# Neighbour sums over normalised rows, with the folded weights applied to each sum

### What is the reference?

```python
z = layernorm(x)
mask = (adj > 0)
agg = mask @ z / maximum(deg, 1)              # deg: row sums of mask
out = concat([z @ W_self + b_self, agg @ W_nb + b_nb], -1) @ W_comb + b_comb
x = x + relu(out)
xf = layernorm(x)
logits = xf @ Wg + bg                         # top 2 of 8 experts, softmax of the two scores
h = gelu(xf @ W1[e] + b1[e]); y = h @ W2[e] + b2[e]
x = x + sum over the two experts of weight * y
```

### Which lines change?

The neighbours are now summed over the normalised rows themselves (`z_hi` and `z_lo` are the two f16 parts of the normalised row). In the main stage each tile's sum is divided by its degree, split into two f16 parts, and transposed together with the tile's own normalised row (eight 128x128 transposes); both are multiplied by the folded weights, twelve products of 256 columns into one bank. The set-up has no per-tile products, transposes or evacuations. The splitting is shared among ScalarE, VectorE and GpSimd. The scales of the folded weights are computed behind the masks of the first two tiles. `adj` is read in runs of 4 KB where it was 1 KB, eight transfers of 256 KB per tile, all from SyncE's queue; x is loaded from SyncE's and ScalarE's queues.

```diff
-
-    adj_v = adj.rearrange("(q k c e) (a n) -> k e q a c n", q=G, k=NG, c=Q, e=B, a=16)
+    adj_v = adj.rearrange("(b k r e) (g j) -> k e g r b j", b=G, k=NG, r=Q, e=B, g=G)
...
+        XCUT = (0, 1, 2, 4, NG)
+
+        def load_x(eng, i, quadrants):
+
+
+            a, b = XCUT[i:i + 2]
+            for g in quadrants:
+                eng.dma_start(x_sb[Q * g:Q * g + Q, B * a:B * b, :].rearrange("p (k e) d -> p k (e d)", e=B),
+                              x_v[g, a:b].rearrange("k c n -> c k n")).then_inc(s_x[i], 16)
...
-            def load_x(k, s):
-                for g in range(G):
-                    sp.dma_start(x_sb[Q * g:Q * g + Q, B * k:B * k + B, :].rearrange("p e d -> p (e d)"),
-                                 x_v[g, k]).then_inc(s, 16)
...
-            for k in range(NG):
-                load_x(k, s_x[min(k, 3)])
-
+            for i in range(len(XCUT) - 1):
+                load_x(sp, i, (0, 1))
...
             def load_adj(t, u, known):
                 for h in range(2):
                     s = 2 * (u % 2) + h
                     if known is None or known >= 2:
                         sp.wait_ge((s_mD, s_mA)[h], t - 1)
-                    for i in range(2):
+                    for g in range(G):
                         if known is not None:
-                            src = adj_v[t // B, t % B, 2 * h + i]
+                            src = adj_v[t // B, t % B, g]
                         else:
-                            src = adj_v[bass.ds(kreg[0], 1), u, 2 * h + i].rearrange("o a c n -> (o a) c n")
-                        sp.dma_start(stage[:, s, i, :], src).then_inc(s_adj[s], 16)
+                            src = adj_v[bass.ds(kreg[0], 1), u, g].rearrange("o r b j -> (o r) b j")
+                        sp.dma_start(stage[Q * g:Q * g + Q, s], src[:, 2 * h:2 * h + 2, :]).then_inc(s_adj[s], 16)
...
             def setup_step(t, u, known):
-                if known == 2:
...
-                pool.wait_ge(s_hi, t + 1)
-                apart(pool)
-                gp.tensor_tensor(hl[:, u % 4, D:2 * D], xh[:, u % 2, :], hl[:, u % 4, 0:D], ALU.subtract).then_inc(s_lo, 1)
+                if u % B != 1:
+                    hi_made(pool, t, u, known)
+                    apart(pool)
+                    gp.tensor_tensor(flat(z_lo, t), xh[:, u % 4, :], z_row(t), ALU.subtract).then_inc(s_loP, 1)
...
+            for i in range(len(XCUT) - 1):
+                load_x(act, i, (2, 3))
...
                 if live(known, 0):
-                    if known is None or known >= 2:
-                        act.wait_ge(s_lo, t - 1)
+                    if known is None or known >= 4:
+                        lo_made(act, t, u, known, 4)
                     act.wait_ge(s_nb, div(t, u, known, 0, B) + 1)
-                    sc.activation(xh[:, u % 2, :], flat(x_sb, t), ACT.Identity, bias=nbx[:, at(t)],
-                                  scale=rs[:, 0, at(t)]).then_inc(s_xh, 1)
-                    if known is None or known >= 4:
-                        act.wait_ge(s_tp, t - 3)
-                    act.wait_ge(s_xh, t + 1)
-                    sc.copy(hl[:, u % 4, 0:D], xh[:, u % 2, :]).then_inc(s_hi, 1)
-                if live(known, 2):
-                    act.wait_ge(s_tp, t - 1)
-                    if known is None or known >= 6:
-                        act.wait_ge(s_zp, t - 5)
-                    sc.copy(xT[:, (u - 2) % 4, :], tp16[(u - 2) % 2]).then_inc(s_xT, 1)
-
-                if known in AHEAD:
-                    i = AHEAD.index(known)
-                    masks(i, i, i)
-
-            AHEAD = (NT - 2, NT)
+                    sc.activation(xh[:, u % 4, :], flat(x_sb, t), ACT.Identity, bias=nbx[:, at(t)],
+                                  scale=rs[:, at(t)]).then_inc(s_xh, 1)
+                if u % 2 == 1 and live(known, 1):
+                    act.wait_ge(s_xh, t)
+                    apart(act)
+                    sc.copy(z_row(t - 1), xh[:, (u - 1) % 4, :]).then_inc(s_hiA, 1)
...
-                sc.activation(mask_v[u % 2][1], stage_v[s], ACT.Sigmoid, bias=m100[:, 0:1], scale=200.0,
+                sc.activation(mask[:, u % 2, 2:4, :], stage[:, s], ACT.Sigmoid, bias=m100[:, 0:1], scale=200.0,
...
-            steps(act, setup_step, 2, NT + 4, tail=2)
+            steps(act, setup_step, 2, NT)
+            for t in range(2):
+                masks(t, t, t)
+            act.wait_ge(s_scw, 1)
+            for w in range(KT):
+                sc.activation(wf[:, 0, w, :], fold[w][:, :], ACT.Copy, scale=scw[:, 0:1]).then_inc(s_wfh, 1)
...
             def main_step(t, u, known):
+                if live(known, AGG):
+                    j, r = t - AGG, (u - AGG) % 4
+                    act.wait_ge(s_dg, 2 * j + 2)
+                    sc.activation(row16[:, at(j), 0:D].rearrange("p o d -> p (o d)"), acc[r % 2][:, 0:D], ACT.Copy, scale=rdeg[:, r:r + 1]).then_inc(s_agh, 1)
...
+                if live(known, AGG):
+                    act.wait_ge(s_atp, j + 1)
+                    if known is None or known - AGG >= 1:
+                        act.wait_ge(s_zp, j)
+                    apart(act)
+                    sc.copy(aT[:, :], etp16[0]).then_inc(s_aev, 1)
...
                     act.wait_ge(s_tp2, t - LOGIT + 1)
-                    if known is None or known - LOGIT >= 4:
-                        act.wait_ge(s_lgp, t - LOGIT - 3)
-                    sc.copy(xT[:, (u - LOGIT) % 4, :], tps[(u - LOGIT) % 2][:, :]).then_inc(s_xT2, 1)
+                    if known is None or known - LOGIT >= 1:
+                        act.wait_ge(s_lgp, t - LOGIT)
+                    apart(act)
+                    sc.copy(xT[:, :], tp2[:, :]).then_inc(s_xT2, 1)
...
-            dve.wait_ge(s_idt, 4)
-            for w in range(2):
-                for t in range(KT):
-                    v.tensor_scalar(bbig[:, w, t, :], ones[:, :], bcol[:, w, t:t + 1], None, ALU.mult).then_inc(s_bb, 1)
...
-            v.tensor_reduce(fmx[:, 1:2], wg_f[:, :, :].rearrange("p t n -> p (t n)"), AX.X, ALU.max, apply_absolute_value=True).then_inc(s_fmx, 1)
...
-            for t in range(KT):
-                dve.wait_ge(s_fold, t + 1)
-                v.tensor_reduce(fmx[:, 2 * t:2 * t + 1], fold[t][:, :], AX.X, ALU.max, apply_absolute_value=True).then_inc(s_fmx, 1)
-            dve.wait_ge(s_cp, 1)
-            v.tensor_tensor(const_bc[:, :], cbank[:, 0:D], const_bc[:, :], ALU.add).then_inc(s_cb, 1)
             stats_b(1)
             stats_b(2)
-            dve.wait_ge(s_fmr, 1)
-            ch = Chain(dve, s_fch, 0)
...
-            powers(ch, fp2[:, :], fin[:, :], fmr[:, 0:2])
...
-                if live(known, 5):
-                    b_ = zbank[(u - 5) % 4]
-                    dve.wait_ge(s_zp, t - 4)
-                    v.tensor_scalar(z_hi[:, at(t - 5), 0:D].rearrange("p o d -> p (o d)"), b_[:, D:2 * D],
-                                    2.0 ** -19, None, ALU.mult).then_inc(s_zhi, 1)
-                    v.scalar_tensor_tensor(self_sb[:, at(t - 5), 0:D].rearrange("p o d -> p (o d)"), b_[:, 0:D],
-                                           scw[:, 2:3], const_bc[:, :], ALU.mult, ALU.add)
-                    dve.wait_ge(s_zhi, t - 4)
-                    v.scalar_tensor_tensor(flat(z_lo, t - 5), b_[:, D:2 * D], 2.0 ** -19,
-                                           z_hi[:, at(t - 5), 0:D].rearrange("p o d -> p (o d)"),
-                                           ALU.mult, ALU.subtract).then_inc(s_zlo, 1)
...
+                if u % 2 == 1:
+                    dve.wait_ge(s_xh, t + 1)
+                    v.tensor_copy(z_row(t), xh[:, u % 4, :]).then_inc(s_hiD, 1)
+                if u % B == 2:
+                    hi_made(dve, t - 1, u - 1, None if known is None else known - 1)
+                    apart(dve)
+                    v.tensor_tensor(flat(z_lo, t - 1), xh[:, (u - 1) % 4, :], z_row(t - 1), ALU.subtract).then_inc(s_loD, 1)
...
-                dve.wait_ge(s_adj[s], 32 * (div(t, u, known, 0, 2) + 1))
...
-                v.tensor_scalar(mask_v[u % 2][0], stage_v[s], 0.0, None, ALU.is_gt, saturate=False).then_inc(s_mD, 1)
+                v.tensor_scalar(mask[:, u % 2, 0:2, :], stage[:, s], 0.0, None, ALU.is_gt, saturate=False).then_inc(s_mD, 1)
...
+            steps(dve, setup_step, 2, NT, tail=3)
+            for t in range(2):
+                masks(t, t, t)
+                mask_transpose(t, t, t)
+
+
+            v.tensor_reduce(fmx[:, 1:2], wg_f[:, :, :].rearrange("p t n -> p (t n)"), AX.X, ALU.max, apply_absolute_value=True).then_inc(s_fmx, 1)
+            for t in range(KT):
...
+            dve.wait_ge(s_cp, 1)
+            v.tensor_tensor(const_bc[:, :], cbank[:, 0:D], const_bc[:, :], ALU.add).then_inc(s_cb, 1)
+            dve.wait_ge(s_fmr, 1)
+            ch = Chain(dve, s_fch, 0)
+            ch(v.tensor_tensor(fmr[:, 0:1], fmr[:, 0:1], fmr[:, 2:3], ALU.max))
+            powers(ch, fp2[:, :], fin[:, :], fmr[:, 0:2])
```

(174 more changed lines are left out.)

130 lines of the change are left out of this document (63 added, 67 removed).

### What does the profiler show before the change?

How to read it: one execution, slowest core, us unless ns; L and a number is a source line. 1 busy time by engine, 2 the same in 40 slices (tenths; PEclk the granted TensorE clock), 3 DMA queues, 4 the chain that set the end, 5 groups by cost and what they waited for, 6 DMA issues and landing times.

```text
span 604.8 us, 14419 instructions
## 1 busy us (share of the span) xinstructions
PE 474.4 (78%) x4216; PEld 388.2 (64%) x4217; DVE 430.2 (71%) x1209; ACT 244.7 (40%) x365; POOL 259.7 (43%) x290
## 2 busy tenths in 40 slices
PE   2489989776986969949779499675999999999800
PEld 2334558665875858838668388564878889778600
DVE  2579895656777677677786697865667667789817
ACT  1379961323333143242333331314555556555401
POOL 2245430111311446234143352465766666566633
PEclk9879999897996988969979889795999999999965
DMA  9980069999997999999999999175566545865387
GB/s 226 234 175 1 1 141 221 239 253 244 311 342 166 269 272 298 261 236 252 249 245 257 241 245 258 65 229 174 176 211 217 153 140 154 305 221 150 98 274 244
DMA packets 93030, 127.75 MB, mean 211 GB/s; under 512 B 9143, under 2 KB 75836, under 8 KB 91840
## 3 DMA queue, kind: packets, MB, share of 16 engines
q1 hardware_dynamic: 80112, 99.23, 67.5%
q0 software_dynamic: 9936, 24.77, 12.4%
q10 hardware_dynamic: 2944, 3.29, 2.1%
HBM read 98.29 MB, written 32.63 MB: 216 GB/s over the span
## 4 chain that ended last, share of the span: by engine, by line
PE 25%; issue 24%; DMA 21%; DVE 15%; POOL 5%; ACT 4%; SPq 4%; DVEq 1%; ACTq 1%; POOLq 0%
DMA stage<-in_adj_dram 16%; PE bank L1141 9%; PE bank L1156 7%; SPq L365 3%; PE bank L1128 3%; PE bank L1048 3%; DVE x_sb L990 2%; DVE mask L766 2%; POOL dispatched L468 2%; DMA bg_bc<-in_L_ffn_bg_dram 2%; PE bank L1060 1%; DMA pair_out<-rows,enum 1%; PE bank L1061 1%; ACT mask L581 1%; POOL rs L495 1%
## 5 line engine op out<-in xcount | busy, mean ns | idle before, releaser
L1060 PE MATMUL bank<-z_flat,maskT 128*128 128x257 f16 x1024 | 246.9, 287 | 41.8 <-DVE tsum L796 20.9
L1061 PE MATMUL bank<-z_lo,maskT 128*128 128x256 f16 x1024 | 246.4, 286 | 0.0
L1060 PEld LDWEIGHTS bank<-z_flat,maskT 128*128 128x128 fp8e4 x1024 | 105.2, 103 | 60.0 <-issue 43.2
L581 ACT ACTIVATE mask<-stage,m 128x2048 fp8e4<-128x2048 int32 x32 | 64.1, 2003 | 179.3 <-DMA stage<-in_adj_dram 179.3
L515 POOL DMA_INDIRECT pair_out<-rows,enum x92 | 96.7, 1051 | 51.2 <-issue 50.3
L1061 PEld LDWEIGHTS bank<-z_lo,maskT 128*128 128x128 fp8e4 x1024 | 105.0, 103 | 16.1
L468 POOL DMA_INDIRECT dispatched<-rows,slot x64 | 73.3, 1146 | 24.5 <-issue 17.1
L495 POOL TENSOR_TENSOR rs<-ve,mhalf 128x1 f32<-128x1 f32 x32 | 21.0, 656 | 141.8 <-DVE ve L816 91.6
L624 ACT ACTIVATE stage<-bank,b1c,sc 128x256 f32<-128x256 f32 x92 | 51.9, 564 | 63.6 <-PE bank L1141 39.5
L1141 PE MATMUL bank<-stage,w 128*128 128x256 f16 x552 | 70.8, 279 | 4.4 <-DVE stage L950 4.0
L1156 PE MATMUL bank<-w,stage 128*128 x552 | 68.3, 274 | 1.3 <-DVE stage L964 1.3
(11 more groups left out here) (149 smaller groups left out, 581.5 us busy)
## 6 DMA issues: line engine op xcount, KB each, us to landing
stage<-in_adj_dram SPq DMA_DIRECT2D x128, 512.0 KB, 12.6
stage<-dispatched SPq DMA_DIRECT2D x46, 258.0 KB
dispatched<-pad SPq DMA_DIRECT2D x16, 258.0 KB, 3.5
x_sb<-in_x_dram SPq DMA_DIRECT2D x32, 128.0 KB, 7.6
wst<-in_L_ffn_W_dram POOLq DMA_DIRECT2D x16, 256.0 KB, 8.5
z_lo<-pair_out SPq DMA_DIRECT2D x4, 1024.0 KB, 5.2
maskT<-pair_out SPq DMA_DIRECT2D x4, 1024.0 KB, 8.2
dispatched<-pad POOLq DMA_DIRECT2D x14, 258.0 KB, 8.5
```

Source lines behind the costliest of these rows:

```text
L581: sc.activation(mask_v[u % 2][1], stage_v[s], ACT.Sigmoid, bias=m100[:, 0:1], scale=200.0, saturate=False).then_inc(s_mA, 1)
L1060: mm(acc[u % 2][:, 0:D + 1], a, z_hi[:, i, :], start=(i == 0), stop=False)
L1061: last = mm(acc[u % 2][:, 0:D], a, z_lo[:, i, :], start=False, stop=(i == NT - 1))
```

### How fast was the old version?

| before | |
|---|---|
| time, median of 3 runs | 616.46 us (610.73 to 625.84) |
| the profiled execution: time, span | 606.9 us, 604.8 us |
| TensorE matmul, busy | 474.4 us (78%) |
| VectorE, busy | 430.2 us (71%) |
| ScalarE, busy | 244.7 us (40%) |
| GpSimd, busy | 259.7 us (43%) |
| mean granted TensorE clock | 0.899 |
| moved by DMA | 127.75 MB, 211 GB/s over the span |

### Faster or slower?

Slower: a run takes 8.3% more time than it did.

The changed kernel takes 663.38 us (median of 10 runs, 659.98 to 665.78), the kernel before 612.29 us (10 runs beside them): a ratio of 1.0832, 95% interval 1.0791 to 1.0873. The change costs about 51 us. The profiled execution of the changed kernel has a span of 665.2 us, 60.4 us more than that of before; before's, 606.9 us, was faster than any of the ten.

A forecast was written before the change was run, and what follows sets the result against it. TensorE was to replace DMA as the main stage's limit, at 9.7 us a tile with waits. 32 us of head start less 16 us gave 16, nearer 14 after start costs: 602 us predicted, range 578 to 626.

The forecast's parts named there:

- the waits of TensorE: Main stage, per tile: TensorE needs about 9.3 us of work, 9.7 us with waits, and replaces DMA as the limit.
- a loss of 0.5 us a tile: Main stage: 32 tiles cost 0.5 us more each, giving back 16 us of the gain.
- for four more transposes: Main stage, TensorE: about 0.45 us more a tile, beside 1.3 us for the products.
- The level of before: Main stage before the change: some 9.2 us a tile, from 31 mask tiles between 75 and 375 us, DMA setting the pace.
- The strongest way to the other side: Main stage: new chain through single buffers on three engines stalls TensorE 1 us a tile, 632 us; chance of slower 0.19.
- The head start of 32 us: Set-up: without products, VectorE's statistics and splitting take 40 to 46 us, so the first neighbour sum starts some 32 us sooner.
- The few us at the start: Start: late scales of the folded weights and the third tile's load cost a few us, bringing the 16 us gain nearer 14.
- DMA did fall back from the limit: Main stage: adjacency in 4 KB runs should keep DMA below TensorE's time a tile, so DMA stops being the limit.
- The clock did not fall: TensorE: no slower clock counted on; a busier TensorE was granted 0.97, against 0.86 to 0.91 in the main stage.

### Why was the prediction wrong?

**The main cause.** The change ties VectorE, ScalarE and TensorE to each other inside every tile of the main stage, so that a stall of one engine reaches the others, and a tile's period grows from 9.83 us to 11.87 (read between 140 and 380 us). From the first neighbour sum to the last this is 61.1 us. In ScalarE's order the f16 cast of the second normalisation stands behind the evacuation of the new transposes (the copy that takes them out of TensorE's bank), and VectorE waits for that cast. So VectorE waits for the middle of TensorE's tile (67.9 us in all, 29.7 before) and can't get ahead. GpSimd does nothing for 7 to 11 us after a maximum over the partitions for an expert's weights, seven times, and these gaps then pass through VectorE to TensorE. Putting the cast ahead of the evacuation on ScalarE, with no work changed, brought the kernel from 1.083 to 1.041 of the time of before: half of the 51 us. Leaving out GpSimd's maximum gave 28 us in the changed kernel and 11 in the kernel before, so the gaps make up some 17 us of what the change costs. The two act on the same stalls and were not run together, so they can't be added, and the rest of the loss was not taken apart.

**The step that failed: the waits of TensorE.** The prediction let TensorE take over from DMA as the limit of a tile, with 9.3 us of its own work and 0.4 us of waits, 9.7 us against 9.2 before: a loss of 0.5 us a tile, 16 us in all. The work was sized rightly. TensorE's busy time a tile grew by 1.8 us, from 8.1 to 9.9, where 1.75 were forecast. (The prediction's 0.45 us "for four more transposes" is the price of eight, 0.22 us for four, and eight is what the main stage got.) But this work was not what cost the time: twelve products and four of the eight transposes a tile, put into the kernel before alone, gave 613.15 us against 612.35. The waits were put at 0.4 us a tile, and TensorE was idle for 2.0 us of each tile (40.5 of 240 us). It waited 61.1 us in all, eleven times, for VectorE to make the second f16 part of the neighbour sum, which the new transposes need, and 39.8 of these lie between 130 and 380 us. Before, it was idle for as long (42.9 of 240 us), yet that idle time could take in work; after, it belongs to a ring of waits and can't. The prediction had followed the new chain of one tile, but not what the engines on it do in between: it took no account of GpSimd's seven gaps, 50 us in the trace of before.

**The level of before.** The 9.2 us a tile that the prediction started from was low: between the first sum and the last the kernel before took 9.83. That lies above the 9.3 us of work which TensorE was to have, so by the prediction's own figures TensorE's work alone would not have become the limit. As measured, 9.9 us, it is about even with 9.83.

**The strongest way to the other side** was a stall of TensorE of 1 us a tile on that chain, and 632 us. That was the right kind, and about half the size: the 61.1 us are 1.9 us a tile.

**The head start of 32 us.** The prediction had the set-up done after 40 to 46 us, a figure that no row stands behind, and the sums starting there, not at 78. They started at 76.2 us, 30 later than forecast. That this still was 11.3 us sooner than before is owed to the kernel before, whose sums started at 87.5 us, not at 78, where the products of its set-up ended. One part of the 30 us is the start: ScalarE issued transfers until 29 us, and the small bias rows behind x landed only at 42, with VectorE waiting for them. With x on one queue again, the sums started at 63.0 us and the kernel took 648.39 us, 15 us less. The other part is the set-up itself: each group of four tiles took 6.06 us with either queue, 48 us for the eight groups, while no engine was full. The Trainium skill says ("DMA: Bandwidth & Descriptors", Rules for kernel authors) that spreading transfers over several issuing engines brings no bandwidth, as they share the same DMA engines, and only saves issue time. On the first the traces are no clean test: in the first 30 us they show 242 GB/s with two queues and 216 with one, at DMA shares of 0.97 and 0.99, with the transfers in another order. On the second they show the other side: the issue time moved onto ScalarE, 0.53 us for one small transfer growing to 7.55.

**The few us at the start** were more. Right behind the scales of the folded weights, VectorE waited 10.6 us, until 97.1 us, for the first expert's weights, whose load now stands behind those scales on GpSimd; TensorE's longest wait, 14.1 us, ends 6 us behind that. By 140 us the changed kernel had done 170 of the pairs, where the kernel before had done 181, though it had started sooner. This is read from the traces; no run takes it away alone.

**What had no term.** From the last neighbour sum to the end the changed kernel took 213.3 us where it had been 202.7. In the runs of the changed kernel with x on one queue, with the cast moved and without GpSimd's maximum it was 210.5 to 212.2, in the kernel before without that maximum 205.9. So some 5 to 11 us of the loss lie behind the main stage; what makes them wasn't isolated.

**What held.** DMA did fall back from the limit (share 0.94 between 140 and 380 us, 1.06 before; ScalarE's wait for adjacency 5.4 us). But that longer runs of adjacency did this isn't shown: tiles came less often, and with 10.5 us a tile, without GpSimd's maximum, the share was back at 1.03. The clock did not fall: 0.93 in that stretch, 0.89 before.

What stays open: with the cast ahead of the evacuation the period is still 10.85 us (708 products in the 240 us), and TensorE is then busy for 216.0 of the 240 us. So with the ring loosened its own work comes near to being the limit, as the prediction had it; how much of the last microsecond is this work and how much are waits wasn't isolated.

### What carries over to other kernels?

Idle time of an engine is room for more work only if the work leaves the waits between engines as they are; test it by adding the work alone to the old kernel, where here 1.5 us a tile cost nothing. When a change inserts a step into an engine's in-order stream, look at what stands behind it: an operation that another engine waits for should not queue behind a wait for a third where the data allow another order. Here one such swap was worth half of the loss. Small transfers that something early waits for belong ahead of bulk transfers in a queue, and bulk transfers don't belong on the queue of an engine that has to compute soon; here moving them off it gave 15 us.

### What did the runs show of the hardware that was not expected?

- GpSimd's next elementwise power after a maximum over the partitions came late, seven times in the run: 5.1 to 9.6 us after its input was ready (in one case 190.57 against 181.7), and after 7.1 to 10.9 us in which GpSimd was idle with nothing in the profile that it waited for. With the maximum replaced by an elementwise sum the gaps went. The Trainium skill has a mechanism that fits ("GPSIMD Engine Reference", Instruction dispatch): the first call of freshly loaded code pays a load of about 6 us that shows as no instruction. No run here shows the load itself.
- Behind half of x in its queue ScalarE was held in the issue of a transfer: 7.55, 3.94, 4.58 and 4.38 us for transfers of 1, 1, 8 and 128 KB, which with x on SyncE's queue took 0.53, 0.49, 0.49 and 0.49 us.
- VectorE's transpose of the mask (128 x 1024 words) took 1.24 us, 1.99 before. The change reads and writes its words in another order of the axes; this wasn't run alone.
- Adjacency in runs of 4 KB gave the main stage's mix of transfers no higher rate for the same DMA share than runs of 1 KB: 248 GB/s at a share of 1.03 without GpSimd's gaps, 258 at 1.06 before.
